# State-space layer: the order of VectorE's weight splits, the squares, the additions to X and the first Exp

**Profiler page.** One profiled execution on the slowest core, in us unless ns is written; L12 is line 12 of the kernel. 1 busy time (PEld: TensorE's weight loads), 2 busy tenths in 40 slices (PEclk: granted clock), 3 DMA queues, 4 the chain that ended last, 5 costly groups with the idle time before them and its releaser, 6 DMA issues. The chain is left out here.

```text
span 3659.3 us, 59512 instructions
## 1 busy us (share of the span) xinstructions
PE 3294.4 (90%) x20076; PEld 2768.1 (76%) x20076; DVE 2468.8 (67%) x4192; ACT 1915.9 (52%) x4044; POOL 762.5 (21%) x804
## 2 busy tenths in 40 slices
PE   5799999989999999999969999996599799999995
PEld 4677777777777777778758888885477688888884
DVE  5567667666677667676667777776666566666665
ACT  4465656656566565666634444442166444444441
POOL 3111121111212112121123333322111022222221
PEclk8899999999999999999989999998799799999997
DMA  2211101011110111110120110100100001100101
GB/s 66 61 38 37 39 27 39 27 43 32 38 33 24 41 38 38 32 33 30 29 82 30 31 40 30 31 28 7 47 1 0 31 30 32 44 31 30 36 6 44
DMA packets 112305, 124.01 MB, mean 34 GB/s; under 512 B 10261, under 2 KB 68010, under 8 KB 111994
## 3 DMA queue, kind: packets, MB, share of 16 engines
q1 hardware_dynamic: 111994, 120.04, 10.6%
HBM read 113.72 MB, written 6.29 MB: 33 GB/s over the span
## 5 line engine op out<-in xcount | busy, mean ns | idle before, releaser
L1972 DVE SCALAR_TENSOR_TENSOR mb_conv<-mb_padded,mb_conv_w,mb_conv 128x512 f32<-128x512 f32 x480 | 373.6, 779 | 175.4 <-ACT mb_conv L1811 134.5
L1543 POOL TENSOR_TENSOR mb_squares<-mb_squares 128x256 f32<-128x256 f32 x128 | 115.3, 901 | 1286.9 <-ACT mb_squares L1860 1286.9
L210 PE MATMUL mb_ps_x<-mb_h_hi,mb_wx_hi 128*128 128x512 f32 x640 | 281.2, 439 | 46.1 <-DVE mb_wx_lo L1960 45.0
L210 PE MATMUL mb_ps_x<-mb_h_hi,mb_wg_hi 128*128 128x256 f32 x1024 | 300.1, 293 | 4.2 <-ACT mb_gate L1841 4.2
L212 PE MATMUL mb_ps_x<-mb_h_hi,mb_wg_lo 128*128 128x256 f32 x1024 | 287.7, 281 | 0.0
L211 PE MATMUL mb_ps_x<-mb_h_lo,mb_wg_hi 128*128 128x256 f32 x1024 | 287.6, 281 | 0.0
L212 PE MATMUL mb_ps_x<-mb_h_hi,mb_wx_lo 128*128 128x512 f32 x640 | 267.5, 418 | 0.0
L211 PE MATMUL mb_ps_x<-mb_h_lo,mb_wx_hi 128*128 128x512 f32 x640 | 266.0, 416 | 0.0
L757 ACT ACTIVATE xa_probs<-xa_masked,xa_negmax 128x128 f32<-128x128 f32 x512 | 199.5, 391 | 115.7 <-DVE xa_negmax L878 115.7
L750 ACT ACTIVATE xa_o_hi<-xa_ps_o 128x512 fp32r<-128x512 f32 x128 | 76.6, 598 | 332.9 <-PE xa_ps_o L212 332.9
L1847 ACT ACTIVATE mb_mix<-mb_ps_s 128x1024 f32<-128x1024 f32 x128 | 131.3, 1026 | 170.5 <-PE mb_ps_s L1660 170.5
(11 more groups left out here) (372 smaller groups left out, 9430.2 us busy)
## 6 DMA issues: line engine op xcount, KB each, us to landing
mb_raw_x<-L_attn_in_proj_w SPq DMA_DIRECT2D x80, 256.0 KB, 2.7
mb_raw_g<-L_attn_in_proj_w SPq DMA_DIRECT2D x64, 256.0 KB, 2.8
mb_raw_o<-L_attn_out_proj_w SPq DMA_DIRECT2D x64, 256.0 KB, 3.1
xa_raw_a<-L_xattn_wq SPq DMA_DIRECT2D x8, 1024.0 KB
xa_raw_a<-L_xattn_wo SPq DMA_DIRECT2D x8, 1024.0 KB, 5.1
xa_raw_a<-L_xattn_Wq SPq DMA_DIRECT2D x8, 1024.0 KB
xa_raw_a<-L_xattn_Wo SPq DMA_DIRECT2D x8, 1024.0 KB, 5.3
mb_segment<-mb_sum_rows SPq DMA_DIRECT2D x256, 8.0 KB
```

The costliest lines, as they stand in the source:

```text
L210: nc.tensor.matmul(dst, a_hi, b_hi, start=first, stop=False)
L1543: nc.gpsimd.tensor_tensor(squares[:, 0:2, :], squares[:, 0:2, :], squares[:, 2:4, :], ALU.add).then_inc(s_pair, 1)
L1972: nc.vector.scalar_tensor_tensor(out=conv[:, part, :], in0=padded[:, part, j:j + P], scalar=taps[j], in1=conv[:, part, :], op0=ALU.mult, o ...
```

**Timings so far.**

| what | value |
|---|---|
| median of 3 runs | 3662.36 us |
| the profiled execution: its time, its span | 3661.21 us, 3659.3 us |
| TensorE matmul busy | 3294.4 us (90%) |
| VectorE busy | 2468.8 us (67%) |
| ScalarE busy | 1915.9 us (52%) |
| GpSimd busy | 762.5 us (21%) |
| mean granted TensorE clock | 0.956 |
| one matmul of 128x512 at 872.12 us, at 879.38 us | 0.39 us, 0.63 us |
| starts of neighbouring matmuls at 872 us, at 879 us | 0.23 us, 0.43 us apart |
| end of the output of b = 6, at the seam near 874 us | 874.15 us |

**Reference program.**

```python
h = x * lax.rsqrt(mean(x * x, -1) + EPS) * norm_w
proj = einsum('bsd,od->bso', h, in_proj_w)        # gate, hBC, dt
hBC = silu(causal_conv(hBC, conv_w, conv_b))      # hidden, B, C
...
M = einsum('bcihn,bcjhn->bcijh', Ch, Bh) * transpose(exp(segsum(Ac)))
Y_diag = einsum('bcijh,bcjhp->bcihp', M, hc)
...
yg = y * silu(gate)
ygr = ygr * lax.rsqrt(mean(ygr * ygr, -1) + EPS)  # within each of 8 groups
out = einsum('bsd,od->bso', y, out_proj_w)
return residual + out
```

**Patch.** VectorE splits tile f1 of the next half group ahead of taking the output of b = 6, the next convolution and all else of the step b = 7. In the second half group, the squares are taken ahead of the output of the same step, and the square of b = 6 moves, on TensorE and VectorE, from the next half group into step 7. The last three additions to X of a group move from the next half group's tile 2 to steps 0 to 2 of its loop over b; the wait of `take_output` for them becomes one for each b. On ScalarE, the first decay sums move behind the first gate, the first Exp moves ahead of the last hidden tiles, and the second gate behind them.

```diff
--- before.py
+++ after.py
@@ -1709,7 +1709,6 @@
                             if f == second and half == 0 and not first_of_all:
                                 output(u * B - 1, B - 1)
                                 if hf == 0:
-                                    squares_of_tokens(g - 1, B - 2)
                                     squares_of_tokens(g - 1, B - 1)
                             if hf == 0 and f in (2, 3) and half == 0:
                                 state_products(g, f - 2)
@@ -1747,6 +1746,8 @@
                         if b == 7 and not last_of_all:
                             project(g1, f0, 1, hf1)
                             turn_weights(g1, "x", f1)
+                        if b == 7 and hf == 1:
+                            squares_of_tokens(g, b - 1)
                         if b >= 1:
                             output(u * B + b - 1, b - 1)
 
@@ -1781,7 +1782,6 @@
                 project(0, 0, 1, 0)
                 groups(pe, group)
                 output(2 * G * B - 1, B - 1)
-                squares_of_tokens(G - 1, B - 2)
                 squares_of_tokens(G - 1, B - 1)
 
             @block.scalar
@@ -1873,8 +1873,6 @@
                             activate(g, f - 1 + half, 1 - half, hf)
                             if f - 1 >= max(first, 2):
                                 take_hidden(g, f - 1, half, hf)
-                    if not first_of_all:
-                        take_decay_sums(u * B, 0)
                     activate(g, final, 1, hf)
                     take_gate(u, 0)
                     if first_of_all:
@@ -1883,11 +1881,13 @@
                         take_hidden(g, final, 1, hf)
                         take_sums()
                         take_decay_sums(u * B, 0)
+                        exponentials(u * B, 0)
                     else:
-                        take_gate(u, 1)
+                        take_decay_sums(u * B, 0)
+                        exponentials(u * B, 0)
                         take_hidden(g, final, 0, hf)
                         take_hidden(g, final, 1, hf)
-                    exponentials(u * B, 0)
+                        take_gate(u, 1)
                     g1, _, f0, f1 = following(g, hf)
                     for b in range(B):
                         if b + 1 < B:
@@ -2052,12 +2052,13 @@
                     nc.vector.tensor_tensor(yg[:], yg[:], gate[b // 2 % 2][:, :, b % 2 * P:(b % 2 + 1) * P],
                                             ALU.mult).then_inc(s_yg, 1)
 
-                def take_output(g, hf, b):
+                def take_output(g, hf, b, first_of_all=False):
 
                     m = (2 * g + hf) * B + b
                     dve.wait_ge(s_out, m + 1)
                     if hf == 0:
-                        dve.wait_ge(s_added, g * B)
+                        if not first_of_all:
+                            dve.wait_ge(s_added, g * B - B + b + 1)
                         nc.vector.tensor_copy(acc[:, b, :], ps_o[:]).then_inc(s_part, 1)
                     else:
                         dve.wait_ge(s_part, m - B + 1)
@@ -2097,13 +2098,9 @@
                         if f == second and not first_of_all:
                             take_output(g - 1 if hf == 0 else g, 1 - hf, B - 1)
                             if hf == 0:
-                                take_squares(g - 1, B - 2)
                                 take_squares(g - 1, B - 1)
                         if hf == 0 and f in (2, 3):
                             mask_products(g, f - 2)
-                        if hf == 0 and f == 2 and not first_of_all:
-                            for b in (B - 3, B - 2, B - 1):
-                                add_output(g - 1, b)
                     convolve(g, final, 1)
                     if first_of_all:
                         place_steps()
@@ -2117,17 +2114,22 @@
                             step_inputs(g, hf, b + 1)
                             mixing(g, u * B + b + 1, b + 1)
                         split_gated(u * B + b, b)
-                        if b >= 1:
-                            take_output(g, hf, b - 1)
-                        if hf == 1 and b >= 2:
-                            take_squares(g, b - 2)
-                        if hf == 1 and b >= 3:
-                            add_output(g, b - 3)
                         if b == 5 and not last_of_all:
                             split_weights(g1, "x", f0)
                         if b == 7 and not last_of_all:
+                            split_weights(g1, "x", f1)
+                        if hf == 1 and b >= 2:
+                            take_squares(g, b - 2)
+                        if b >= 1:
+                            take_output(g, hf, b - 1, first_of_all)
+                        if hf == 1 and b == 7:
+                            take_squares(g, b - 1)
+                        if hf == 1 and b >= 3:
+                            add_output(g, b - 3)
+                        if hf == 0 and b < 3 and not first_of_all:
+                            add_output(g - 1, B - 3 + b)
+                        if b == 7 and not last_of_all:
                             convolve(g1, f0, 0)
-                            split_weights(g1, "x", f1)
 
                 def group(g, first, last):
                     half_group(g, 0, first, False)
@@ -2145,7 +2147,6 @@
                 convolve(0, 0, 0)
                 groups(dve, group)
                 take_output(G - 1, 1, B - 1)
-                take_squares(G - 1, B - 2)
                 take_squares(G - 1, B - 1)
                 for b in (B - 3, B - 2, B - 1):
                     add_output(G - 1, b)
```

**Outcome.** The changed kernel takes 3558.43 us (median of 4 runs, 3556.57 to 3563.81), the kernel before 3662.27 us in the same comparison.

A forecast was written before the change was run, and what follows sets the result against it. TensorE was taken to bound the state-space layer. Gains of 39, 21 and 15 us, 75 at most, less 20 to 25 us for tighter chains, led to 3610 us, between 3587 and 3642.

The forecast's parts named there:

- The pause at the inner seam goes, 3.4 us and 1.5 us of slow matmuls: Where hf turns from 0 to 1 (8 seams), splitting f1 first removes TensorE's pause and the slow matmuls after it: 39 us.
- At the group end about 2.3 us come back through the moved square: At 7 group ends, the square waits for the split; 2 us of wait and 1 us of clock won each, 21 together.
- The squares' own waits, 15.5 us, mostly go: TensorE's waits of squares for squares, 15.5 us in all, mostly vanish; counted as 15 us.
- both classes of wait for a low half: TensorE's two longest classes of wait, for VectorE's low half of a split weight tile, sit at the seam of two half groups.
- 75 us at most: Upper limit of the gain in the state-space layer: 39 for inner seams, 21 for group ends, 15 for squares.
- Exp ahead of the second gate starts the first mixing earlier, but adds changes of ScalarE's table: ScalarE's new order: an earlier first mixing, gain not sized, against added table changes of 1.28 us each.
- The rival that put 41 us of it on TensorE's path: Two more table loads in each of 16 half groups delay TensorE, 41 us; strongest way to slower, chance of slower 0.06.
- That the additions to X cost little: Moved into the loop over b, where VectorE idles for TensorE (1.32 us in one step), the additions cost little.
- 20 to 25 us taken off the sum for tighter chains through ScalarE and VectorE behind the seam: Behind the seam, chains through ScalarE and VectorE that the pause had hidden take back 20 to 25 us.

**Why the prediction missed.**

**The main cause of the outcome.** The change is 104 us faster (3558.43 us for 3662.27) mainly because VectorE splits the next half group's weights, and takes the squares, ahead of work that TensorE does not wait for at that point. With these two moves alone the kernel took 3587.4 us, 73 us less. The early splits alone gave 37.5 us, all at the seams between the two halves of a group (inner seams); the moved squares alone gave 14.9 us. At a group's end the two need each other: with the splits alone, TensorE stood 7.7 us waiting for VectorE to take one square, and the group end did not get shorter by more than 0.1 us; with both it got 5.6 us shorter.

**The pause at the inner seam goes, 3.4 us and 1.5 us of slow matmuls.** Right in mechanism. TensorE's pause of 3.41 us for the low half of tile f1 is gone, the granted clock behind it is 1.00 where it was 0.51, and the seam is 4.8 us shorter with the splits alone. About 0.8 us of that belongs to tile f0, which the forecast had not seen, so the priced part measured about 4.0 us for 4.9. The Trainium skill, "TensorE: Matmul & The Clock Gate", section Terms, puts the penalty at the time at the low clock times (1 − K/N), where K/N is the granted share of the clock. The trace agrees: at 0.51 neighbouring matmuls start 0.43 us apart, for 0.23 us at full clock, so 3.4 us at the low level cost about 1.6 us.

**At the group end about 2.3 us come back through the moved square.** The size is right: the wait measured 2.31 us. At five of the seven group ends matmuls of 0.63 us follow (the clock is at 0.50 behind the wait at 923 us), so there this pause still costs clock too; at the other two the clock stays at 1.00.

**The squares' own waits, 15.5 us, mostly go.** Right at the seven group ends: with the squares alone moved, 0.8 us of that wait was left and the kernel was 14.9 us faster. Two things the forecast did not see. The same wait would have taken all of the split's gain at the group ends, had the squares stayed in their old places. And the moved square makes a new wait of 4.19 us in the last group, which has no projection of a next group to fill it, with the clock at 0.51 behind; the end of the layer got about 5 us longer by it.

**The step that failed: the reading of the waits as pauses at the seam, and with it what was left out of the sum.** The forecast put both classes of wait for a low half, 43.9 and 32.8 us, at the seam of two half groups. The trace of before has 15 waits in the first class, 17 us together, that stand in the loop over b, for tile f0, and six of 1.4 us in the second that stand behind the additions to X:

```profile
861.06 0.47 PE L210 MATMUL mb_ps_x<-mb_h_hi,mb_wx_hi 128*128 128x512 f32 x1 [1.18 <-DVE mb_wx_lo L1960]
```

So the forecast priced the seams and the squares at 75 us at most, and set three other parts at nothing. Runs give them about 48 us together:

- The early split of f0 in step b = 5 was overlooked in the diff. With that split alone put back, the changed kernel took 3577.76 us, 19 us more.
- "Exp ahead of the second gate starts the first mixing earlier, but adds changes of ScalarE's table" was left without a number. It is worth 18 us: with ScalarE's old order and all else changed the kernel took 3576.61 us. TensorE's waits for the mixing, 17.4 us before, fell to 3.8. Thirty more table loads, 160 for 130 at the three lines of the layer, put 38 us on ScalarE (30 times 1.28), and TensorE's waits show little of it: those for the gates grew from 3.9 us (longest 0.3) to 7.1 us (longest 0.6). The rival that put 41 us of it on TensorE's path was wrong.
- That the additions to X cost little was the wrong sign. Three of them stood ahead of the split of a weight tile that TensorE waited for. Moving them gave about 11 us: with the splits and squares moved and ScalarE's order old, the kernel took 3576.61 us with this move and 3587.4 us without, and a wait of 10.8 us (7 times, up to 1.8) ended. The intervals of the two ratios overlap, so the size is less sure than that it is a gain.

**20 to 25 us taken off the sum for tighter chains through ScalarE and VectorE behind the seam.** The size was about right, the reason in part. Such waits did appear: behind the inner seam TensorE now waits six times about 1 us for VectorE to take the output bank, 6.3 us in all, and had no such wait before. The new wait in the last group took about 5 us, and no step of the forecast had it. An estimate from the lengths of the seams, with 0.8 and 2.0 us taken off for f0, gives 32 us for the 39 of the inner seams (8 times 4.0 us) and 25 us for the 36 of the group ends with their squares (7 times 3.6 us). Why the group ends fell short stays open. Splits and squares with f0 gave 73 us; if f0 is worth its 19 us there too, the steps that the forecast did price gave 54, and its 75 less the discount is 50 to 55. The kernel with the early split of f1 and the squares but not of f0 was not measured, so this last division is argued and not shown. The parts left out carry the miss: 3610 less 48 is 3562, beside 3558 measured.

**What to carry to other kernels.**

On an engine that serves a busier one, order the work of a step by who waits for it, not by where the data belongs: the low half of a weight and a one-column square go ahead of evictions, sums and convolutions that the busy engine does not wait for yet. When a pause is taken away, look along the busy engine for the next instruction whose signal comes from the same late place; here a square of 0.15 us swallowed the whole gain of a group end until it was moved too. Look at the last turn of a loop by itself: a move that is free while the next group's work stands beside it cost about 5 us where there was none. And read the diff against the table of waits: every class there that the diff touches needs a price of its own, and the places of its waits looked up one by one, the 1.2 us ones too: with 15 of them back, the kernel took 19 us more.

**What the runs showed of the hardware.**

A stall of TensorE can cost more than its length. After the change the low clock, with matmuls of 0.63 us for 0.39, follows five of the seven waits of 2.3 us for a square (granted clock 0.50 behind the one at 923 us) and not the other two (1.00 behind the ones at 509 and 1338 us). Before, it followed the waits of 3.41 us (0.51), and no matmul of 0.63 us followed those of 1.2 and 1.4 us for tile f0 and behind the additions. Over the layer the waits fell by 75 us and the busy time on the same matmuls by another 29.

A change of ScalarE's table cost little more than its load of 1.28 us: the load begins 0.02 us after the activation before it ends, and the next activation starts 0.01 us after the load (810.05, 1.28, 811.34). Without a load the next activation began 0.11 us before the end of the one before (825.09 and 0.60, then 825.58), so the change puts it off by about 1.4 us. The Trainium skill, "ScalarE: Activation LUTs", section "What ACT_TABLE_LOAD costs", has about 1283 ns for the load, which the trace agrees with, and a drain of about 1380 ns for a total of 2.66 us, which it does not.
